# Windowed attention: turned weights placed once a step into doubled buffers, loads issued singly, weighing moved ahead of the deviation

### What does this kernel compute?

```python
qkv = einsum('bhwc,oc->bhwo', group_norm(x), w_qkv)           # 32 groups of 2 channels, 9x9 pixels
win = qkv at 16 windows of 3x3 pixels, stride 2               # 9 pixels a window
q, k, v = heads(win)                                          # 4 heads of 16
attn = softmax(einsum('bhwid,bhwjd->bhwij', q, k) * 16 ** -0.5 + bias)
out = einsum('bhwij,bhwjd->bhwid', attn, v)
canvas = sum of the windows' outputs, each added at its pixels
h1 = layer_norm(einsum('bhwc,oc->bhwo', canvas, w1) + b1) * ln_g + ln_b
return x + einsum('bhwc,oc->bhwo', gelu(h1), w2) + b2
```

### What does the change do?

turned and flat now hold all four rounds of a step and are doubled by step. place_w runs once in an iteration with four DMAs, each of a 32-partition block, after the fourth copy. attend's four rounds all stand in the iteration after the placement, in quarters 0 to 3. turn_w's first round for a step moves into the last quarter of the iteration before, the one that weighs the step. ScalarE's copies follow both. The three input loads of a step are issued at three places of ScalarE's iteration in place of one. GpSimd weighs the first half ahead of pixel_rstd and widen_rstd (the norm's deviation). The ring of xres loses one buffer, and the DMA scratch of the program is set to 1024.

```diff
@@ -44,11 +44,10 @@
     NWIN = PAIRS * 2 * WINS
     KJ, KI = NWIN, 3 * NWIN
     FEAT = NT * NWIN
-    LAG_PROJ, LAG_SCORE, LAG_TURN, LAG_PUT, LAG_HID, LAG_OUT = 1, 2, 3, 5, 6, 8
-    ATTEND = 3
+    LAG_PROJ, LAG_SCORE, LAG_TURN, LAG_ATTEND, LAG_PUT, LAG_HID, LAG_OUT = 1, 2, 3, 4, 5, 6, 8
     XRING = 4
     VRING = 3
-    RING = LAG_OUT + 2
+    RING = LAG_OUT + 1
 
     x_v = x.rearrange("(s m k) r c f -> s m (k r c) f", m=4, k=PAIRS).rearrange("s m (p n) f -> s n p m f", n=XPARTS)
     out_v = out.rearrange("(s m k) r c f -> s m (k r c) f", m=4, k=PAIRS).rearrange("s m (p n) f -> s p m (n f)", n=XPARTS)
@@ -87,8 +86,8 @@
         top = [sb(f"top{j}", ECOLS // NT) for j in range(2)]
         total = [sb(f"total{j}", ECOLS // NT) for j in range(2)]
         wgt = [sb(f"wgt{j}", PAIRS * 2 * P) for j in range(2)]
-        flat = [sb(f"flat{j}", 2 * TCOLS) for j in range(2)]
-        turned = [sb(f"turned{j}", BLOCKS * 2 * TCOLS) for j in range(2)]
+        flat = [sb(f"flat{q}", 4 * TCOLS) for q in range(2)]
+        turned = [sb(f"turned{q}", BLOCKS * 4 * TCOLS) for q in range(2)]
         att = [sb(f"att{q}", FEAT) for q in range(2)]
         canvas = [sb(f"canvas{q}", FEAT) for q in range(2)]
         hid = sb("hid", HCOLS)
@@ -144,7 +143,7 @@
         y_out = [sem(f"y_out{q}") for q in range(RING)]
         v_put = [sem(f"v_put{q}") for q in range(2)]
         v_in = [sem(f"v_in{q}") for q in range(VRING)]
-        w_placed = [sem(f"w_placed{j}") for j in range(2)]
+        w_placed = [sem(f"w_placed{q}") for q in range(2)]
         o_put = [sem(f"o_put{q}") for q in range(2)]
         o_in = [sem(f"o_in{q}") for q in range(2)]
         x_turned = [sem(f"x_turned{j}") for j in range(2)]
@@ -248,15 +247,16 @@
                             sp.dma_start(view(vd[s % VRING], (kk * 2 + g) * BLOCK + hh * KEYS, KEYS, hh * VRUN,
                                               (VPX, 4), (1, VRUN)), src).then_inc(v_in[s % VRING], 16)
 
-            def place_w(s, j):
+            def place_w(s):
+                q = s % 2
 
                 if s == 0:
                     sp.wait_ge(turned_zero, 2)
-                after(sp, av_done[2 * j + 1], s)
-                sp.wait_ge(w_copied[2 * j + 1], s + 1)
+                after(sp, av_done[3], s - 1)
+                sp.wait_ge(w_copied[3], s + 1)
                 for n in range(BLOCKS):
-                    sp.dma_start(view(turned[j], n * BLOCK, BLOCK, n * 2 * TCOLS, (1, 2 * TCOLS)),
-                                 flat[j][n * BLOCK:(n + 1) * BLOCK, :]).then_inc(w_placed[j], 16)
+                    sp.dma_start(view(turned[q], n * BLOCK, BLOCK, n * 4 * TCOLS, (1, 4 * TCOLS)),
+                                 flat[q][n * BLOCK:(n + 1) * BLOCK, :]).then_inc(w_placed[q], 16)
 
             def put_o(s):
                 q = s % 2
@@ -281,11 +281,9 @@
                 if runs(t - LAG_PUT):
                     get_o(t - LAG_PUT)
                 if runs(t - LAG_TURN):
-                    place_w(t - LAG_TURN, 0)
+                    place_w(t - LAG_TURN)
                 if runs(t - LAG_PROJ):
                     put_v(t - LAG_PROJ)
-                if runs(t - LAG_TURN):
-                    place_w(t - LAG_TURN, 1)
                 for s in leaving(t):
                     store(s)
 
@@ -393,11 +391,11 @@
                 if runs(t):
                     group_rstd(t, 0)
                     normalise(t, 0)
+                if runs(t - LAG_SCORE):
+                    weigh(t - LAG_SCORE, 0)
                 if runs(t - LAG_HID):
                     pixel_rstd(t - LAG_HID)
                     widen_rstd(t - LAG_HID)
-                if runs(t - LAG_SCORE):
-                    weigh(t - LAG_SCORE, 0)
                 if runs(t - LAG_PROJ):
                     add_b2(t - LAG_PROJ)
                 if runs(t):
@@ -450,9 +448,9 @@
             def copy_w(s, r):
                 act.wait_ge(w_turned[r], s + 1)
 
-                after(act, w_placed[r // 2], landed(s - 1, BLOCKS, 1))
-                at = r % 2 * TCOLS
-                nc.scalar.activation(flat[r // 2][:, at:at + TCOLS], ps[:, TB:TB + TCOLS], ACT.Copy).then_inc(w_copied[r], 1)
+                after(act, w_placed[s % 2], landed(s - 2, BLOCKS))
+                at = r * TCOLS
+                nc.scalar.activation(flat[s % 2][:, at:at + TCOLS], ps[:, TB:TB + TCOLS], ACT.Copy).then_inc(w_copied[r], 1)
 
             def copy_av(s, r):
                 q = s % 2
@@ -471,12 +469,12 @@
                 after(act, hid_squared, s)
                 nc.scalar.activation(hid[:, :], ps[:, HB:HB + HCOLS], ACT.Identity, bias=b1_mid[:, :]).then_inc(hid_copied, 1)
 
-            def load_x(s):
+            def load_x(s, n):
                 slot = s % XRING
 
-                after(act, biased, s - XRING + 1)
-                for n in range(XPARTS):
-                    nc.scalar.dma_start(view(xin[slot], 0, XROWS, n * 4 * C, (C, 4), (1, C)), x_v[s][n]).then_inc(x_in[slot], 16)
+                if n == 0:
+                    after(act, biased, s - XRING + 1)
+                nc.scalar.dma_start(view(xin[slot], 0, XROWS, n * 4 * C, (C, 4), (1, C)), x_v[s][n]).then_inc(x_in[slot], 16)
 
             def gelu(s):
                 q = s % 2
@@ -487,10 +485,10 @@
                                      scale=lng[:, :]).then_inc(gelu_done, 1)
 
             def iteration(t):
-                if runs(t - LAG_TURN - 1):
-                    copy_av(t - LAG_TURN - 1, 0)
+                if runs(t - LAG_ATTEND - 1):
+                    copy_av(t - LAG_ATTEND - 1, 3)
                 if runs(t - LAG_TURN):
-                    copy_w(t - LAG_TURN, 0)
+                    copy_w(t - LAG_TURN, 1)
 
                 for s in leaving(t):
                     if s >= NSTEP - 2:
@@ -502,27 +500,31 @@
                     copy_v(t - LAG_PROJ, 0)
                 if runs(t - LAG_HID):
                     copy_hid(t - LAG_HID)
-                if runs(t - LAG_TURN - 1):
-                    copy_av(t - LAG_TURN - 1, 1)
+                if runs(t - LAG_ATTEND):
+                    copy_av(t - LAG_ATTEND, 0)
                 if runs(t - LAG_TURN):
-                    copy_w(t - LAG_TURN, 1)
+                    copy_w(t - LAG_TURN, 2)
+                if runs(t + 2):
+                    load_x(t + 2, 0)
                 if runs(t - LAG_SCORE):
                     exponential(t - LAG_SCORE, 0)
                 if runs(t - LAG_PROJ):
                     copy_k(t - LAG_PROJ, 0)
                     copy_q(t - LAG_PROJ, 0)
-                if runs(t - LAG_TURN - 1):
-                    copy_av(t - LAG_TURN - 1, 2)
+                if runs(t + 2):
+                    load_x(t + 2, 1)
+                if runs(t - LAG_ATTEND):
+                    copy_av(t - LAG_ATTEND, 1)
                 if runs(t - LAG_TURN):
-                    copy_w(t - LAG_TURN, 2)
+                    copy_w(t - LAG_TURN, 3)
                 if runs(t - LAG_PROJ):
                     copy_v(t - LAG_PROJ, 1)
-                if runs(t - LAG_TURN - 1):
-                    copy_av(t - LAG_TURN - 1, 3)
-                if runs(t - LAG_TURN):
-                    copy_w(t - LAG_TURN, 3)
+                if runs(t - LAG_ATTEND):
+                    copy_av(t - LAG_ATTEND, 2)
+                if runs(t - LAG_TURN + 1):
+                    copy_w(t - LAG_TURN + 1, 0)
                 if runs(t + 2):
-                    load_x(t + 2)
+                    load_x(t + 2, 2)
                 if runs(t - LAG_SCORE):
                     exponential(t - LAG_SCORE, 1)
                 if runs(t - LAG_PROJ):
@@ -530,11 +532,12 @@
                     copy_q(t - LAG_PROJ, 1)
 
 
-            load_x(0)
-            load_x(1)
+            for s in range(2):
+                for n in range(XPARTS):
+                    load_x(s, n)
             act.wait_ge(halves_ready, 2)
             for j in range(2):
-                nc.scalar.activation(turned[j][:, :], view(nought, 0, P, 0, (0, BLOCKS * 2 * TCOLS)), ACT.Copy).then_inc(turned_zero, 1)
+                nc.scalar.activation(turned[j][:, :], view(nought, 0, P, 0, (0, BLOCKS * 4 * TCOLS)), ACT.Copy).then_inc(turned_zero, 1)
             whole(iteration)
 
         @block.vector
@@ -761,7 +764,7 @@
 
             def attend(s, r):
 
-                pe.wait_ge(w_placed[r // 2], landed(s, BLOCKS, 1))
+                pe.wait_ge(w_placed[s % 2], landed(s, BLOCKS))
                 pe.wait_ge(v_in[s % VRING], landed(s, 2 * BLOCKS, VRING))
 
                 after(pe, av_copied[(r - 1) % 4], s if r == 0 else s + 1)
@@ -769,11 +772,11 @@
                     for hp in range(2):
                         for e in range(2):
                             at = a * VPX + r // 2 * 8 + r % 2 * 4 + hp * 2 + e
-                            of = r % 2 * TCOLS + e * ORDERED + (a * 2 + hp) * NT
+                            of = r * TCOLS + e * ORDERED + (a * 2 + hp) * NT
                             ins = nc.tensor.matmul(
```

(13 more changed lines are left out.)

### What did one profiled run look like?

How to read it: one execution, slowest core, us unless ns; L and a number is a source line. 1 busy time by engine, 2 the same in 40 slices (tenths; PEclk the granted TensorE clock), 3 DMA queues, 4 the chain that set the end, 5 groups by cost and what they waited for, 6 DMA issues and landing times. The chain is left out here.

```text
span 1157.7 us, 54295 instructions; the slowest of 8 cores (1133.1 to 1157.7 us)
## 1 busy us (share of the span) xinstructions
PE 1050.5 (91%) x21790; PEld 882.0 (76%) x21790; DVE 932.7 (81%) x2891; ACT 867.9 (75%) x1726; POOL 850.2 (73%) x1163
## 2 busy tenths in 40 slices
PE   7989999999989998999999999899999998999886
PEld 7767877777777777878777777777787877778775
DVE  5867888889878888988888988888798888888612
ACT  4867887787777787878778778888777887878630
POOL 4758778877867877886777787787688777778522
PEclk8989999999999999999999999999999999999977
DMA  3566777778777777776777777776777776776752
GB/s 78 134 175 179 187 196 204 199 197 217 188 195 194 196 200 201 199 200 185 212 188 204 204 203 197 194 203 185 200 212 187 203 208 182 202 201 180 179 144 85
DMA packets 278508, 216.95 MB, mean 187 GB/s; under 512 B 107506, under 2 KB 242162, under 8 KB 278260
## 3 DMA queue, kind: packets, MB, share of 16 engines
q1 hardware_dynamic: 193012, 192.25, 61.8%
q10 hardware_dynamic: 85248, 21.24, 8.4%
HBM read 93.07 MB, written 82.58 MB: 152 GB/s over the span
## 5 line engine op out<-in xcount | busy, mean ns | idle before, releaser
L442 ACT ACTIVATE kmask<-ps 32x360 f32<-32x360 f32 x512 | 236.3, 461 | 16.7 <-PE ps L710 12.2
L354 POOL TENSOR_TENSOR wgt<-prob,total 128x144 f32<-128x144 f32 x512 | 239.0, 499 | 10.6 <-DVE total L617 10.4
L773 PE MATMUL ps<-turned,vd 128*32 128x72 f32 x8192 | 200.6, 237 | 44.5 <-DMA turned<-flat 41.0
L773 PEld LDWEIGHTS ps<-turned,vd 128*32 128x32 f32 x8192 | 162.6, 148 | 70.2 <-DMA turned<-flat 49.3
L710 PE MATMUL ps<-xn,wqk_s 128*128 128x360 f32 x512 | 178.4, 471 | 18.6 <-ACT vnat L432 18.0
L328 POOL TENSOR_TENSOR gn_rstd<-gn_var,minus_half 128x4 f32<-128x4 f32 x128 | 129.6, 1012 | 68.9 <-DVE gn_var L585 59.0
L364 POOL TENSOR_TENSOR hid_sq<-hid 128x324 f32<-128x324 f32 x64 | 46.5, 726 | 176.3 <-ACT hid L472 176.3
L759 PE MATMUL ps<-cst,wgt 128*128 128x128 f32 x1024 | 170.0, 289 | 1.1 <-issue 0.6
L448 ACT ACTIVATE prob<-prob 128x576 f32<-128x576 f32 x128 | 87.9, 687 | 108.2 <-POOL xres L386 55.4
L421 ACT ACTIVATE qbd<-ps,cst 128x480 f32<-128x480 f32 x256 | 159.1, 676 | 3.3
L368 POOL TENSOR_TENSOR ln_rstd<-ln_var,minus_half 108x12 f32<-108x12 f32 x64 | 145.3, 2271 | 17.4 <-DVE ln_var L636 16.9
(11 more groups left out here) (52 smaller groups left out, 1886.9 us busy)
## 6 DMA issues: line engine op xcount, KB each, us to landing
turned<-flat SPq DMA_DIRECT2D x512, 72.0 KB, 3.7
o_scr<-att SPq DMA_DIRECT2D x128, 288.0 KB, 4.8
canvas<-o_scr SPq DMA_DIRECT2D x64, 576.0 KB, 5.4
vd<-v_scr SPq DMA_DIRECT2D x512, 64.0 KB, 2.6
v_scr<-vnat SPq DMA_DIRECT2D x64, 360.0 KB, 3.9
xin<-in_x ACTq DMA_DIRECT2D x192, 108.0 KB
out_y<-xres SPq DMA_DIRECT2D x64, 324.0 KB
cst<-in_consts SPq DMA_DIRECT2D x1, 131.0 KB, 3.5
```

The lines of the kernel that those rows point to most:

```text
L354: ins = nc.gpsimd.tensor_tensor(view(wgt[j], 0, P, w * PAIRS * P + hh * KEYS + 2 * w, (BLOCK, 16), (5, 3), (1, 3)), view(prob[j], 0, P, hh ...
L442: ins = nc.scalar.activation(kmask[j][n * 32:n * 32 + 32, n * QCOLS:(n + 1) * QCOLS], ps[n * 32:n * 32 + 32, KB:KB + QCOLS], ACT.Copy)
L773: ins = nc.tensor.matmul(view(ps, 64 * e + 32 * hp, 32, OB + a * 4 * NT, (16 * NT, 2), (1, 4 * NT)), view(vd[s % VRING], 0, P, at, (VREST, ...
```

### What were the times without the change?

| what | value |
| --- | --- |
| median of 3 runs | 1150.66 us |
| the profiled execution's own time | 1159.54 us |
| its span on the slowest core (core 7) | 1157.7 us |
| spans of the eight cores | 1133.1 to 1157.7 us |
| TensorE matmuls busy | 1050.5 us (91%) |
| VectorE busy | 932.7 us (81%) |
| ScalarE busy | 867.9 us (75%) |
| GpSimd busy | 850.2 us (73%) |
| turned<-flat, 512 DMA issues of 72 KB | 3.7 us to landing, median |
| ScalarE idle ahead of the exponential (L448) | 108.2 us |
| GpSimd, power of the pixels' variance (L368) | 2271 ns each |

### Did it help?

The edit saved 2.8% of the run time.

The changed kernel takes 1118.7 us (median of 4 runs, 1113.23 to 1119.93); the kernel before takes 1150.54 us beside it (median of 4 runs). The ratio is 0.9717, 95% interval 0.9675 to 0.9759: 31.8 us less. The profiled execution's own time is 1117.65 us, and its slowest core (core 1) has a span of 1115.3 us.

A forecast was written before the change was run, and what follows sets the result against it. The prediction took the tensor engine as the bound: minus 41 us of attend's waits, 15 to 20 back, minus 3 to 5 from loads and queue, about 26 us less, 1125 us, range 1103 to 1153.

The forecast's parts named there:

- TensorE's waits bound the kernel: Mid-run, the tensor engine bounds the kernel: busy 91% of the span, idle about 107 us, 41.0 of it attend awaiting placed weights.
- the late attend at 625.25: Attend starts 1.77 us late, after the second half's four placements; this wait, 41.0 us in 32 waits, should mostly go.
- SyncE's chain would just meet attend: On SyncE's queue, canvas load near 620.3, placement ending near 623, with 4 us to land: just meets attend near 628.
- The weighing's 0.7 us of slack: Weighing ahead of the deviation gives the first half's same-iteration turn about 0.7 us of slack; missing it could eat the gain.
- The term of 3 to 5 us for the single loads and the shorter queue: Spread input loads on ScalarE and fewer placements on SyncE's queue: about 3 to 5 us less.
- The give-back of 15 to 20 us: Of the 41 us saved at attend, 15 to 20 were expected back as canvas and placement waits.
- the sum: Minus 41 us, 15 to 20 back, minus about 3 to 5 for loads and queue: about 26 us less.

### Why was the prediction right, and where it was not?

The prediction was 1125 us, 1103 to 1153, and faster; the kernel took 1118.7. The main cause: attend's first round waited for a placement of its own iteration, and now that it stands in the next one it does not. With single loads and the earlier weighing, but attend, its placements and buffers as before (the ring of xres and the DMA scratch too), the kernel gained 1.0% (0.9896) and TensorE stood 37 to 58 us a core before the placed weights; with the whole change it gained 2.8% (0.9717) and TensorE stood there 1 to 2 us. The move pays only together with the other two parts. With the three loads put back ahead of the second exponential the kernel lost 1.8% against the one before, and with the weighing back behind the deviation only 0.6% was left; the single loads are the one part that gains by itself, 1.1%.

- That TensorE's waits bound the kernel held: the span fell by 42.4 us and its waits by 42.8 us on the slowest cores, with its busy time the same.
- The wait was read off the wrong transfer. The prediction set the late attend at 625.25 against the second half's placements, issued from 622.08. That attend is a step's first round, which reads the first half; its placements were issued from 618.24, behind the vd loads and the canvas load in SyncE's queue:

```profile
618.24 2.44 SPq L258 DMA_DIRECT2D turned<-flat  x4
```

All 235 waits of attend for placed weights, on all eight cores before, are of the first round: the second half was never late. On the slowest core the first half's placements stood behind the queue and not behind their own copy in 61 of 64 steps, and left 2.96 us after that copy (median). The remedy works all the same: without its wait the first round would have come 3.4 us after the last of its placements was issued, and they needed 3.4 us more to land; now it comes 6.2 us after, and they need 3.8 (medians over all cores). But a smaller one, the first half's placements ahead of the canvas load in the queue, lay nearer, and no run tries it.

- That SyncE's chain would just meet attend was too careful. The placements end 14.4 us into the iteration (619.57 after turn_w at 605.16), as forecast (14.8), and attend needs them 19.8 us into it; at 4.1 us median to land there is more than a microsecond to spare. That their end came out as forecast is luck: the prediction had them wait in the queue behind the canvas load, while in 55 of 64 iterations the queue stood ready for them and waited for ScalarE's fourth copy, 106.3 us in all. The canvas load goes out 8.7 us into the iteration, not 12.1: ScalarE, rid of its lump, makes the copy that releases the store of attend's output 1.6 us into the iteration, where the prediction took the old place of 3.2.
- The weighing's 0.7 us of slack was nearly right, 0.9 us measured, and that a miss there eats the gain was right too: with the old order the turn waited 1.1 us in each of 62 iterations.
- The term of 3 to 5 us for the single loads and the shorter queue was mis-sized in both halves. The single loads alone gain 1.1%, some 13 us, and in the new order they are worth 4.6% (1.0182 against 0.9717). The copies that release SyncE's store and TensorE's projection stand in ScalarE's order: with the loads lumped again SyncE's queue waited 185.1 us for the store's copy, against 119.7, and TensorE's projection 13.5 us for its copy, against 0.4. The shorter queue is worth nothing: with eight placements again the kernel took 1118.5 us.
- The give-back of 15 to 20 us came, but not as canvas and placement waits: those fell to 9.8 and 1.3 us. It came as 29.4 us of issue waits (for nothing that the profile shows) on the slowest core, 2.8 before, which the prediction did not have at all. By their timing they are code arriving late. On that core there are 27 such waits, and each ends 1.28 to 1.62 us after the end of a transfer of queue q8, the one that the page lists as instruction, 174 packets and 2.85 MB; there is one such transfer in some 6.4 us (1115.3 us / 174).
- That the time came within 7 us of the forecast is therefore luck in part. On the slowest cores the waits for the canvas and for ScalarE's copies fell by 33.2 us, where the sum had 3 to 5 for the loads and the queue and expected the canvas to wait longer; 26.6 us more of issue waits took most of that back.

One of these waits in the timeline of TensorE after, core 1:

```profile
163.98 1.06 PE L745 MATMUL ps<-kmask,qbd 128*30 128x60 f32 x58
166.79 0.30 PE L745 MATMUL ps<-kmask,qbd 128*30 128x60 f32 x6 [1.75 <-issue]
```

The engine stops between two of 64 like matmuls, where no semaphore is waited for; the code transfer before it ended at 165.22. The Trainium skill (Runtime: NRT & Kernel Launch, Instruction fetch mechanics) says that code is refilled in blocks of 16 KiB and that the cost of crossing one is mostly hidden. The size agrees (2.85 MB in 174 packets is 16.4 KB each), and in the kernel before the cost is nearly hidden, 0.4 to 4.2 us of issue waits a core; here it is not, 21 to 30 us.

Open: why the code arrives late more often now. In every variant where TensorE waits elsewhere in most iterations the issue waits are small: 0 to 7 us with the weighing late, 6 to 9 without the later attend, and with eight placements most of what attend waited more came off them. That fits waits in which the code catches up, but with the loads lumped ahead of the exponential both kinds were long (28 to 48 us of issue), so crowded transfers may have a part. The changed kernel's trace fits that: over its eight cores the code transfers with a stall behind them took no longer than the others (1.04 against 1.02 us), but began 8.1 us after the one before instead of 5.5, and in the 2.5 us ahead of them the DMA engines' busy share was 0.97 against 0.88 (medians). No run isolates it.

### What carries over to other kernels?

Where several waits stand one behind the other, taking one away shows the next: the single loads gained 1.1%, and attend's wait grew from 30 to 45 us a core to 47 to 69. Find which transfer a late consumer needs, and whether that transfer waits for its data or for its place in a queue: the waits before were all for the first half's weights, which stood ready behind a canvas load. A consumer moved past the end of its iteration is safe only if all that must now happen in the freed iteration has slack; look for the copy or the order on another engine that it now depends on, and move that with it. Issue DMAs one at a time between instructions of the issuing engine, and never in a lump ahead of the instruction that the others wait for: the same three loads cost 54 to 59 us at one place and some 6 to 10 at another.

### What was not expected of the hardware?

TensorE, with fewer waits on data, stood before late code loads: 21 to 30 us a core, some of it in the middle of runs of equal matmuls.

One of VectorE's small operations was stretched by GpSimd's. The add that makes gn_var, 4 columns, takes 0.17 us alone; in the kernel before it started at 606.74 and took 1.03 us, to 607.77, while GpSimd's add of x and b2 ran from 605.93 to 607.74. With the weighing moved, the mean of this add fell from 693 to 339 ns, and VectorE's busy time by 87 us (45 of it this add, 40 the canvas sums). No gain clear of the noise came of it: with the single loads alone the kernel took 0.9887 of the time before, with the weighing moved as well 0.9896. The Trainium skill (SBUF — State Buffer, SBUF: two separate sides) says that the two engines share a pair of ports as an exclusive lock, which certain VectorE instructions and those of GpSimd hold for the whole instruction; the end of the one at the other's end agrees (607.77 and 607.74).
